# Graph convolution: scores beside the left projection, unnormalised attention, centred weights, layer 1 two batches behind

### Which function is being tuned?

```python
def layer(h, params):                      # two layers, D = 384, S = 128
    u = jnp.einsum('bid,bjd->bij', h, h) / temper
    a = jax.nn.softmax(u, axis=-1)
    delta = a * adjacency_matrix
    attn = delta / (jnp.sum(delta, axis=-1, keepdims=True) + 1e-10)
    hl = h @ wl.T + b_l;  hs = h @ ws.T + b_s;  hr = h @ wr.T + b_r
    diag_a = jnp.diagonal(attn, axis1=1, axis2=2)
    ctx = einsum('bij,bjd->bid', attn * upper, hl) + diag_a[..., None] * hs \
        + einsum('bij,bjd->bid', attn * lower, hr)
    mean = ctx.mean(-1, keepdims=True);  var = ctx.var(-1, keepdims=True)
    o = (ctx - mean) / jnp.sqrt(var + LN_EPS) * g + beta      # LN_EPS = 1e-12
    return (jax.nn.relu(o), None)
...
x = _layernorm(x + graph_convolution(x, adj))
x = _layernorm(x + attention_and_feed_forward(x, adj))
```

### Which lines change?

- The hidden rows (transposed) lie beside the left weights in one tile, so that one product of 512 columns gives the left projection and the scores; each layer has two places for them, one for even and one for odd batches, on either side of the weights. The separate score products are gone.
- The attention is left unnormalised: the adjacency is split ahead of time into upper, lower and diagonal (on GpSimd), the exponential is multiplied by those, and the denominator enters as a further column of the context's sum of squares.
- The weights and biases are centred over the output at the start, so that the context has mean zero; its variance is one Square with an accumulator on ScalarE. Layer 0's gain, shift and Relu are applied in one activation as columns behind the transposes.
- Layer 1 runs two batches behind layer 0. A step's context product comes in the next step, behind the right projection.
- Left and right projections get their bias in one instruction, their high part in one; both low parts are on GpSimd. The hidden rows' low part moves from GpSimd to VectorE.

```diff
-        def scores(q, full):
-            wait(pe, s_exp, q)
-            for k in range(KC):
-                mm = pe.matmul(p_u[:, 0:S], full[:, k, :], full[:, k, :], start=(k == 0), stop=(k == KC - 1))
-            mm.then_inc(s_u, 1)
...
+        wh_hi = [sb(f"a_wh_hi{l}", [128, KC, S + D + S], F32R) for l in range(N_LAYER)]
+        wh_lo = [sb(f"a_wh_lo{l}", [128, KC, S + D + S], F32R) for l in range(N_LAYER)]
...
+        def beside(odd):
+            return (slice(S + D, S + D + S), slice(S, S + D + S), slice(D, D + S), slice(0, D)) if odd else \
+                (slice(0, S), slice(0, S + D), slice(0, S), slice(S, S + D))
...
 # TensorE
+                def product(out, n, moving_hi, moving_lo):
                     for k in range(KC):
+                        hi, lo = h_hi(n.layer, n.odd)[:, k, :], h_lo(n.layer, n.odd)[:, k, :]
+                        pe.matmul(out, hi, moving_hi[:, k, :], start=(k == 0), stop=False)
+                        pe.matmul(out, hi, moving_lo[:, k, :], start=False, stop=False)
+                        mm = pe.matmul(out, lo, moving_hi[:, k, :], start=False, stop=(k == KC - 1))
+                    return mm
...
+                def half(n):
+                    l = n.layer
+                    _, with_input, _, projected = beside(n.odd)
+                    pe.wait_ge(s_lo[l], n.batch(1 - 2 * l))
+                    weights_ready(n, L)
+                    wait(pe, s_hlr, n.no if n.before == l else n.no - 1)
+                    product(p_lrl[:, 2 * l, :], n, wh_hi[l][:, :, with_input], wh_lo[l][:, :, with_input]).then_inc(s_p_lu, 1)
+                    weights_ready(n, R)
+                    wait(pe, s_hlr, n.no)
+                    product(p_lrl[:, 1, projected], n, *(w[l][R - 1][:, :, :] for w in (w_rs_hi, w_rs_lo))).then_inc(s_p_r, 1)
+                    if norms_layer(n, 0):
+                        transposes(n.norms[1], n.no - 2)
+                    if not n.first:
+                        context(n.no - 1, n.before)
+                    weights_ready(n, SELF)
+                    wait(pe, s_hs, n.no)
+                    product(p_hs[:, 0:D], n, *(w[l][SELF - 1][:, :, :] for w in (w_rs_hi, w_rs_lo))).then_inc(s_p_hs, 1)
+                    pe.wait_ge(s_attn, n.no + 1)
+                    wait(pe, s_aT_lo, n.no)
+                    for a in (UPPER, LOWER):
                         mm = pe.transpose(p_aT[:, a * 128:(a + 1) * 128], attn[:, a, :], ident[:, :])
...
 # VectorE, one step in its order
+                def half(n):
+                    if makes_shift(n):
+                        dve.wait_ge(s_stats2, n.batch(-4))
+                    if not n.first:
+                        projection_self(n.no - 1, n.before)
+                        if makes_shift(n):
+                            outer_mean(n.batch(-5))
+                        attention_lo(n.no - 1)
+                        if makes_shift(n):
+                            outer_var(n.batch(-5))
+                    scores_max(n)
+                    if takes_input(n):
+                        input_lo(n, 1)
+                    if makes_residual(n):
+                        residual(n.batch(-4), n.off - 4, n.ring_count(-4))
+                    attention(n)
...
+                    denominator(n)
...
+                    projections(n)
+                    if not n.first:
+                        context_sum(n.no - 1, 1 - n.par)
+                    if norms_layer(n, 0):
+                        hidden_lo(n)
+                    if makes_stats(n):
+                        outer_stats(n.batch(-4), n.off - 4)
...
+                def projections(n):
+                    dve.wait_ge(s_p_r, n.no + 1)
+                    wait(dve, s_hl_lo, n.no)
+                    wait(dve, s_hr_lo, n.no)
+                    dve.tensor_tensor(hlr[:, :, :], p_lrl[:, n.layer:n.layer + 2, beside(n.odd)[3]], rows[n.layer][:, 0:2, :],
+                                      ALU.add).then_inc(s_hlr, 1)
...
 # ScalarE, one step in its order
+                def variance(q, par):
+                    act.wait_ge(s_ctx_s, q + 1)
+                    wait(act, s_var, q)
+                    wait(act, s_rstd, q)
+                    act.activation(square[:, 0:D + 1], ctx_s[par][:, :], ACT.Square, scale=float(D) ** -0.5,
+                                   accum_out=var[:, 0:1]).then_inc(s_var, 1)
...
+                def half(n):
+                    if n.norms is not None:
+                        variance(n.no - 2, n.par)
+                    if not n.first:
+                        attention_hi(n.no - 1)
+                    if takes_input(n):
+                        input_hi(n, 1)
+                    if n.norms is not None:
+                        norm(n.no - 2, n.par, *n.norms)
+                    act.wait_ge(s_bias_exp, n.no + 1)
+                    act.activation(expo[:, :], scores(n), ACT.Exp, bias=exp_bias[:, 0:1],
+                                   scale=TEMPER_INV, accum_out=sums[n.par][:, 2:3]).then_inc(s_exp, 1)
+                    if makes_x1(n):
+                        outer_norm(n.i, n.off - 5)
+                    if norms_layer(n, 0):
+                        transposed(n)
+                    projections_hi(n.no)
...
 # GpSimd, one step in its order
+                def half(n):
+                    if n.norms is not None:
+                        norm_scale(n.no - 2)
+                    if not n.first:
+                        projection_lo(n.no - 1, n.before, s_hl_lo)
+                        projection_lo(n.no - 1, 1 - n.before, s_hr_lo)
+                    if norms_layer(n, 1):
+                        gain_and_shift(n.no - 2, n.norms[1])
+                    if makes_shift(n):
+                        outer_scale(n.batch(-5))
+                    if n.layer == 0 and n.has_batch(1):
+                        adjacency_parts(n, 1)
```

More of the change, by code:

```diff
@@ L108, in phase_graph_conv @@
         s_rows = [sem(f"s_rows{l}") for l in range(N_LAYER)]
+        s_gain_cols = sem("s_gain_cols")
+        s_rsum = sem("s_rsum")
+        s_mean = sem("s_mean")
+        s_centred = sem("s_centred")
+        s_rows_ready = [sem(f"s_rows_ready{l}") for l in range(N_LAYER)]
         s_whi = sem("s_whi")
@@ L123, in phase_graph_conv @@
[L123 to L135, removed]
@@ L152, in phase_graph_conv @@
-        s_centred2 = sem("s_centred2")
-        s_rstd2 = sem("s_rstd2")
-        s_x1 = sem("s_x1")
[L155 to L165, removed]
+        s_t, s_t_full = sem("s_t"), sem("s_t_full")
+        s_hi = [sem(f"s_hi{l}") for l in range(N_LAYER)]
+        s_lo = [sem(f"s_lo{l}") for l in range(N_LAYER)]
@@ new lines, in phase_graph_conv, with __init__, batch, has_batch @@
+        s_var, s_rstd, s_normed = sem("s_var"), sem("s_rstd"), sem("s_normed")
+        s_gained, s_o, s_y = sem("s_gained"), sem("s_o"), sem("s_y")
+        s_stats2, s_mv2, s_var2 = sem("s_stats2"), sem("s_mv2"), sem("s_var2")
+        s_rstd2, s_shift2 = sem("s_rstd2"), sem("s_shift2")
+        s_x1 = sem("s_x1")
+        s_ahi, s_alo = sem("s_ahi"), sem("s_alo")
+        class Half:
+            def __init__(self, i, off, layer):
+                self.i, self.off, self.layer = i, off, layer
+                self.static = isinstance(i, int)
+                self.t = t = i * RING + off
+                self.first = self.static and t == 0
+                self.lead_in = self.static and t < 2
+                self.lead_out = self.static and t >= n_batch
+                steady = i * (2 * RING) + (2 * off - 2 + layer)
+                self.no = t if self.lead_in else N_HALF + t - n_batch - 2 if self.lead_out else steady
+                self.par = off % 2 if self.lead_in or self.lead_out else layer
+                self.odd = off % 2
+                self.before = 0 if self.static and t <= 2 and layer == 0 else 1 if self.lead_out else 1 - layer
+                self.norms_odd = 0 if self.static and self.no == 2 else (off - 1) % 2
+                if self.static and (t == 2 or t == n_batch):
+                    self.norms = 0, (self.no - 2 if t == 2 else n_batch - 1)
+                elif self.lead_in:
+                    self.norms = None
+                elif self.lead_out:
+                    self.norms = 1, n_batch - 3
+                else:
+                    self.norms = layer, self.batch(-1 - 2 * layer)
+            def batch(self, d):
+                return self.i * RING + (self.off + d)
+            def has_batch(self, d):
+                return not self.static or 0 <= self.t + d < n_batch
+            def ring_count(self, d):
+                return self.i * 16 + 16 * ((self.off + d) // RING + 1)
@@ new lines, in norms_layer, with takes_input, makes_residual, makes_shift @@
+        def norms_layer(n, layer):
+            return n.norms is not None and n.norms[0] == layer
+        def takes_input(n):
+            return (n.layer == 1 or n.lead_in) and not n.lead_out and n.has_batch(1)
+        def makes_residual(n):
```

(263 more changed lines are left out.)

611 lines of the change are left out of this document (189 added, 422 removed).

### What does the profiler show before the change?

The page is one execution under the profiler, slowest core; times in us unless marked ns, Lnnn a source line. Parts: engine busy times, 40 slices in busy tenths (PEclk is TensorE's granted clock), DMA queues, the critical chain, the costliest instruction groups (busy, mean ns, idle before and its releaser), DMA issues. The chain is left out here.

```text
span 2521.0 us, 50738 instructions
## 1 busy us (share of the span) xinstructions
PE 2423.8 (96%) x16672; PEld 2217.8 (88%) x16672; DVE 1707.0 (68%) x4566; ACT 1122.6 (45%) x2588; POOL 1090.2 (43%) x1199
## 2 busy tenths in 40 slices
PE   7999999999999995999999999979999999999997
PEld 7999999999999984888888888869999999999997
DVE  7999999999999982554555555653555555555555
ACT  4555555555555552565555555542222222222221
POOL 4666666666666671122222222250343334333344
PEclk9999999999999997999999999989999999999999
DMA  4111111111111112121222122240111111111110
GB/s 153 46 47 43 45 49 42 45 49 45 44 46 45 49 41 81 40 64 58 61 65 64 57 71 64 73 152 13 54 48 50 37 50 47 41 49 37 56 45 25
DMA packets 105577, 138.15 MB, mean 55 GB/s; under 512 B 11504, under 2 KB 102128, under 8 KB 105456
## 3 DMA queue, kind: packets, MB, share of 16 engines
q1 hardware_dynamic: 105456, 136.43, 17.1%
HBM read 98.64 MB, written 37.75 MB: 54 GB/s over the span
## 5 line engine op out<-in xcount | busy, mean ns | idle before, releaser
L1508 ACT ACTIVATE c_hid<-c_p_f,c_b_col 128x512 f32<-128x512 f32 x192 | 132.5, 690 | 512.2 <-PE c_p_f L1647 506.3
L1554 DVE CAST c_hid_hi<-c_hid 128x512 fp32r<-128x512 f32 x192 | 105.4, 549 | 317.0 <-ACT c_hid L1508 317.0
L1664 PE MATMUL c_p_f<-c_w_hi,c_hid_hi 128*128 128x384 f32 x768 | 259.0, 337 | 4.7 <-DVE c_hid_lo L1556 4.7
L1665 PE MATMUL c_p_f<-c_w_lo,c_hid_hi 128*128 128x384 f32 x768 | 259.1, 337 | 0.0
L1666 PE MATMUL c_p_f<-c_w_hi,c_hid_lo 128*128 128x384 f32 x768 | 257.9, 336 | 0.0
L1645 PE MATMUL c_p_f<-c_xT_hi,k_w_hi 128*128 128x512 f32 x576 | 232.8, 404 | 1.2 <-DVE c_xT_lo L1540 1.2
L1647 PE MATMUL c_p_f<-c_xT_hi,k_w_lo 128*128 128x512 f32 x576 | 227.5, 395 | 0.0
L1646 PE MATMUL c_p_f<-c_xT_lo,k_w_hi 128*128 128x512 f32 x576 | 226.1, 392 | 0.0
L1456 POOL TENSOR_TENSOR c_r_rms<-c_mean_sq,k_exponent 128x1 f32<-128x1 f32 x64 | 49.1, 768 | 407.5 <-DVE c_mean_sq L1573 407.5
L1011 POOL TENSOR_TENSOR b_r_rms<-b_mean_sq,k_exponent 128x1 f32<-128x1 f32 x64 | 35.2, 550 | 299.0 <-DVE b_mean_sq L1137 299.0
L1025 ACT ACTIVATE b_prob<-b_prob,b_neg_max 128x128 f32<-128x128 f32 x512 | 162.0, 391 | 1.0 <-DVE b_neg_max L1098 1.0
(11 more groups left out here) (205 smaller groups left out, 7740.2 us busy)
## 6 DMA issues: line engine op xcount, KB each, us to landing
x_scratch<-k_x_out SPq DMA_DIRECT2D x128, 192.0 KB, 1.9
c_x_in<-x_scratch SPq DMA_DIRECT2D x32, 768.0 KB, 4.5
k_x_ring<-x_scratch SPq DMA_DIRECT2D x68, 192.0 KB, 2.5
a_xT_in<-in_x_T_dram SPq DMA_DIRECT2D x64, 192.0 KB, 2.6
k_x_ring<-in_x_dram SPq DMA_DIRECT2D x64, 192.0 KB, 2.3
b_x_res<-x_scratch SPq DMA_DIRECT2D x64, 192.0 KB, 2.6
out_dram<-c_o_out SPq DMA_DIRECT2D x64, 192.0 KB, 1.9
a_adj_in<-in_adj_dram SPq DMA_DIRECT2D x64, 64.0 KB, 2.0
```

What stands on the lines that cost most here:

```text
L1508: act.activation(hid[:, :], p_f1[par][:, :], ACT.Silu, bias=b1_col[:, f:f + 1]).then_inc(s_silu, 1)
L1554: dve.tensor_copy(hid_hi[par][:, :], hid[:, :]).then_inc(s_hid_hi, 1)
L1664: pe.matmul(p_f2[b][:, 0:D], hid_hi[par][:, c], w2_hi[:, f, :], start=(f == 0), stop=False)
L1665: pe.matmul(p_f2[b][:, 0:D], hid_hi[par][:, c], w2_lo[:, f, :], start=False, stop=False)
```

### What were the times without the change?

| what | value |
|---|---|
| median of 3 runs | 2519.65 us (2516.35 to 2520.41) |
| profiled execution, its own time | 2522.71 us |
| its span in the trace | 2521.0 us |
| TensorE busy over the span | 2423.8 us, 96% |
| VectorE busy | 1707.0 us, 68% |
| ScalarE busy | 1122.6 us, 45% |
| GpSimd busy | 1090.2 us, 43% |

### What did the forecast say?

The prediction took TensorE to bound the graph stage: 2519.65 - 41 (scores) - 12 (waits) + 6 (longer start), about 2472 us, between 2444 and 2502 us.

### Faster or slower?

Run time stayed within half a per cent, up by 0.15%.

The changed kernel takes 2523.94 us (median of 20 runs, 2519.03 to 2527.91), the kernel before 2519.22 (20 runs beside them): ratio 1.0015, 95% interval 1.0009 to 1.0022. It is slower by 0.15%. The forecast was 2472 us, a gain; the measured time lies 52 us above it.

What follows compares the result with a forecast made beforehand.

Steps and rivals of the forecast that it cites:

- That VectorE would be relieved to 5.8 us a step, below TensorE's 6.8: Graph stage: VectorE gives statistics, reciprocal and one low part to GpSimd, takes the hidden low part; 5.8 us a step.
- That TensorE saves 0.32 us a step in the scores and 0.1 in waits: Graph stage: score products go (0.86 us), nine products widen (0.54); smaller waits before transposes; 41 and 12 us in all.
- the step's tail, the context sum and the hidden low part: End of a layer-0 step: 0.59 and 0.55 us, awaited by the next left product, expected just about in time.
- The case named for the other side: In-order chain from score maximum to hidden low part, 1 us late in 64 layer-0 steps: about 2549 us; slower 0.09.
- That the start costs 6 us: Start: row means, centring and small loads ahead of first projections and layer 1's weights, about 6 us more.

Runs made afterwards that it cites:

- the ring opened: Exponential written to PSUM instead of SBUF, against the changed kernel: 2464.59 us, ratio to the kernel before 0.9766.

### Why was the prediction wrong?

The main cause: in the changed kernel a VectorE instruction that reads two tensors from SBUF and starts behind a GpSimd instruction is held until about the end of that instruction. These holds close a ring through VectorE, ScalarE and GpSimd that is longer than TensorE's step. With nothing but the exponential moved to PSUM, so that its two products with the adjacency have one SBUF input each, the kernel takes 2464.59 us instead of 2523.94, some 59 us less, and its step falls from 7.14 to 6.68 us (start of one left projection to the next, mean of steps 14 to 118, counted from 0; 7.21 in the kernel before). The 0.46 us a step come to 59 over 128 steps. With GpSimd's two low parts cut to two columns each, work left out, the step is 6.68 us as well and the time 2462.67. With the holds left in place and only GpSimd's first low part put ahead of the norm's power the step is 6.79 and the time 2493.06: that order is a link of the ring too.

The ring, in the changed kernel's timeline: GpSimd's second low part ends at 509.91, the attention product that it held at 510.20; the diagonal follows, the three-column denominator is held by the adjacency split until 511.60; then the biased left and right projections (to 512.5), their high part and the square on ScalarE (to 513.9), the norm's power on GpSimd (to 514.5) and its two low parts, the second ending at 516.77. Round once in 6.86 us, in the other layer's step in 7.42, where the gain and shift do the holding: 7.14 on average, which is the measured step. TensorE only looks in from the side: it waits for the second low part ahead of the lower half of the context, 0.3 to 0.5 us a step.

**That VectorE would be relieved to 5.8 us a step, below TensorE's 6.8.** This step failed. It priced each instruction by its row, and the rows hold the shape but not the company. From 300 to 800 us VectorE was busy 6.8 us a step (475.80 us over 70.0 steps); with the exponential in PSUM it is 5.0 (372.88 over 74.9), with the same instructions. The difference of 1.8 is waiting that the profile counts as busy. Against the same instructions free of it (0.42, 0.16, 0.30, 0.58 and 0.55 us), the attention product lost 0.81 us, the denominator 0.71, the diagonal 0.34, and, in every second step, the residual 0.30 and the input's low part 0.22: about 2.1 us a step by these means (the records of neighbours overlap a little, so the busy time shows less).

The kernel before had the warning in it. These are three of its VectorE instructions with two SBUF inputs, with the shortest, median and longest time in ns:

```profile
L593 DVE SCALAR_TENSOR_TENSOR a_e_adj<-a_expo,a_adj_in x69: 294/623/633, 303.1 to 793.8; 128x128 f32<-128x128 f32 x69
L601 DVE SCALAR_TENSOR_TENSOR a_denom<-a_z_sum,a_e_sum x69: 146/153/508, 304.1 to 794.9; 128x1 f32<-128x1 f32 x69
L634 DVE TENSOR_TENSOR a_hr_lo<-a_hr,a_hr_hi x70: 804/870/958, 299.7 to 798.1; 128x384 fp32r<-128x384 f32 x70
```

The exponential times adjacency took 0.61 us beside GpSimd and 0.29 the one time that it ran alone; the denominator of one column took 0.51 in one step of a pair, beside GpSimd, and 0.15 in the other; a low part took 0.87 where the same shape free of holds takes 0.55. With one input in PSUM there was no such difference: in the run with the exponential in PSUM the sum of the projections and their bias took 0.958 us beside GpSimd and without it. In the kernel before the loss stayed at some 0.8 us a step, five holds in a pair of steps. The change joined the two bias sums into one and took the norm's statistics off VectorE, but left nearly every GpSimd instruction to meet a VectorE one of two SBUF inputs: seven of 384 columns and seven holds in a pair of steps.

The Trainium skill states this on the page "SBUF — State Buffer", section "SBUF: two separate sides": a VectorE instruction with two SBUF inputs and a GpSimd instruction that reads SBUF share a port pair as an exclusive lock, and the later one fully blocks. The trace agrees: 1.23 against 0.42 us for one shape, and no effect on the instruction with one PSUM operand (0.958 us either way). It agrees on the later one too. In the kernel before, VectorE's residual sum and layer 0's gain on GpSimd start within 0.06 us of each other: 34 times of 35 the sum takes its free 0.55 us and the gain some 1.38, where layer 1's gain of the same shape takes 1.02; the one time that the gain is 0.03 us ahead it takes 1.02 and the sum 1.41. So GpSimd is held as well: in the changed kernel its second low part, behind a VectorE instruction that the first one had held, takes 1.33 us instead of 1.01, which lengthens the ring.

**That TensorE saves 0.32 us a step in the scores and 0.1 in waits.** This held, and was a little small: with the ring opened the step is 0.535 us shorter than before (7.214 to 6.679), 0.42 had been forecast. The nine widened products are paced at 0.23 us, as priced. The kernel with the ring opened is 7 us below the forecast of 2472.

**That the step's tail, the context sum and the hidden low part, is the place that could hold TensorE.** It was the wrong place. Both kept their price (0.60 and 0.55 us), and the next left product does not wait for this hidden low part, as the prediction had it: it starts at 512.33, the low part at 512.93. With layer 1 two batches behind, it needs the one that was made a pair of steps earlier. The wait came at the context products, on GpSimd. The case named for the other side (2549 us, a layer-0 step 1 us late) had the right kind of cause, an in-order chain, but not its link: GpSimd was not in it.

**That the start costs 6 us.** This held. Step 3, which in the changed kernel is the first of layer 1, starts its left projection at 47.8 us instead of 41.6, 6.3 later; 3.2 of them are there at the first product (13.1 against 10.0), behind the row means and the centring. What the prediction left out comes behind it. From step 3 to step 14 the changed kernel takes 85.8 us, the kernel before 80.4, so step 14 starts 11.7 us later (133.7 against 122.0). In these steps GpSimd also splits the attention's weights; with the exponential in PSUM they take 77.1 us, so here too it is the ring that lost the time. And between the last step's left projection and the attention stage's first product another 3.9 us are lost (22.3 against 18.3 us), as in the run with the exponential in PSUM (22.2). The start and the end are read from the traces; no run undid the centring or the second batch of lag alone.

In sum, by the traces: 11.7 us lost by step 14, 10.3 won back from there to the last step, 3.9 lost at the stage's end, 5.3 us net. The medians differ by 4.7. The two traced executions as a whole differ by 1.1 us only, since the stages behind, which were not changed, took some 4 us less in the one than in the other.

### What carries over to other kernels?

Before a VectorE instruction is priced by its row, ask where its two inputs lie and what GpSimd does at that moment: here two SBUF inputs behind a GpSimd instruction cost the rest of that instruction, even for three columns, and a GpSimd instruction behind such a VectorE one waited in its turn. Putting one input into PSUM, where ScalarE wrote its result, took the holds off the critical ring, and the products cost no more from there (0.425 against 0.41 us). When work moves from one engine to another, walk the ring of engines once round and compare its length with the bound's step: a bound that merely keeps its work can be overtaken by a ring in which no engine looks full.

### What did the runs show of the hardware that was not expected?

- A held instruction's time goes more by what is left of GpSimd's instruction than by its own size: three columns took 0.83 to 0.92 us beside GpSimd and 0.16 us alone, 128 columns 0.98 and 0.29, 256 columns 1.23 and 0.41.
- GpSimd's power of one column did not hold VectorE: with the order on GpSimd changed, an attention product of two SBUF inputs took 0.41 us beside it. The power itself then took 0.87 us on average instead of 0.55, so it seems that GpSimd waited for VectorE there; no run shows it apart.
- The attention product costs the same from PSUM (0.425 us) as from SBUF when free (0.41), although it reads the exponential twice, once for the upper and once for the lower part.
